# An earlier expert load from another queue, and a later second count and scatter

### What does this kernel compute?

```python
x = x + jnp.tanh(g_xattn[2]) * _L2_xattn_ref(_layernorm(x, axis=-1), ctx_2048, L2_xattn_Wq, L2_xattn_Wk, L2_xattn_Wv)
x = x + jnp.tanh(g_ffn[2]) * _L2_ffn_ref(_layernorm(x, axis=-1), L2_ffn_wa, L2_ffn_rg, ...)   # 16 experts, top 2, 2 shared
x = x + jnp.tanh(g_xattn[3]) * _L3_xattn_ref(_layernorm(x, axis=-1), ctx_2048, ctx_2048, L3_xattn_gamma)
x = x + jnp.tanh(g_ffn[3]) * _L3_ffn_ref(_layernorm(x, axis=-1), L3_ffn_gate_weight, ...)     # 16 experts, top 4, 1 shared
```

### What was edited?

The layer 2 experts (three DMAs) are started by ScalarE at its step -3, ahead of which it has no work in this block except a wait for GpSimd's masks; before, SyncE started them behind all the row loads. In layer 3 the second count moves from step 15 to step 16, and GpSimd's scatters are shared out otherwise (4, 6, 6, 20 in steps 12 to 15 become 6, 6, 24 in steps 13 to 15), always at the end of a step.

```diff
--- before.py
+++ after.py
@@ -764,7 +764,6 @@
                     if b >= 2:
                         sp.wait_ge(row_added, 4 * (b - 1))
                     sp.dma_start(rows[:, b % 2], of_token[:, b]).then_inc(ready[b % 2], 16)
-                load_experts(sp, 2)
 
             @block.gpsimd
             def _(pool):
@@ -1000,6 +999,8 @@
 
                 act.wait_ge(mask_ready, 7)
                 for b in iterations:
+                    if b == -3:
+                        load_experts(act, 2)
                     for n in range(N):
                         if there(b):
                             exps(b, *divmod(n, G))
@@ -1192,8 +1193,8 @@
                                for i, (n, t) in enumerate(((2 * NB, NB), (2, 2), (2, 2), (2, 2))))
             router = small["l3_router"]
             groups = ((0, FIRST), (FIRST, LAST))
-            count_in = (11, 15)
-            scatter_in = {12: 4, 13: 6, 14: 6, 15: 20}
+            count_in = (11, 16)
+            scatter_in = {13: 6, 14: 6, 15: 24}
             gf = carve([P, 1])
             head_mean = carve([P, NB, 2])
             guess = carve([P, 2])
@@ -1341,10 +1342,6 @@
                                             ).then_inc(scattered, 16)
 
                 sent = itertools.product(range(LAST), range(4))
-                def send(b):
-                    for t, i in itertools.islice(sent, scatter_in.get(b, 0)):
-                        scatter(t, i)
-
                 for b in range(NB + 3):
                     if there(b):
                         if b >= 2:
@@ -1355,14 +1352,12 @@
                         queries_side(b)
                     if there(b - 3) and b - 3 < OWN_ROOTS:
                         roots(b - 3)
-                    if b < 13:
-                        send(b)
                     if b + 3 < NB:
                         head_factors(b + 3)
                     if POOLED <= b + 4 < NB:
                         head_join(b + 4)
-                    if b >= 13:
-                        send(b)
+                    for t, i in itertools.islice(sent, scatter_in.get(b, 0)):
+                        scatter(t, i)
 
             @block.tensor
             def _(pe):
```

### What does the profiler show before the change?

How to read it: one execution, slowest core, us unless ns; L and a number is a source line. 1 busy time by engine, 2 the same in 40 slices (tenths; PEclk the granted TensorE clock), 3 DMA queues, 4 the chain that set the end, 5 groups by cost and what they waited for, 6 DMA issues and landing times. The chain is left out here.

```text
span 1287.8 us, 25581 instructions
## 1 busy us (share of the span) xinstructions
PE 1082.7 (84%) x7222; PEld 797.4 (62%) x7223; DVE 757.9 (59%) x2790; ACT 493.4 (38%) x1309; POOL 604.1 (47%) x958
## 2 busy tenths in 40 slices
PE   4568799999999993999997899957987876899970
PEld 4355688877777772566656666634554545688860
DVE  6767444244444445687753654457778775555547
ACT  0046222113333330566653234423665552244430
POOL 5551017723333335555562514444664675455550
PEclk9998599999999996899997999977998986899995
DMA  9778973213333333111500234440000622366648
GB/s 391 227 249 279 340 233 110 105 54 104 106 108 108 108 95 114 50 54 66 220 35 26 81 84 133 136 157 16 2 2 2 251 89 84 112 165 165 165 119 320
DMA packets 92302, 169.46 MB, mean 132 GB/s; under 512 B 11102, under 2 KB 70750, under 8 KB 91230
## 3 DMA queue, kind: packets, MB, share of 16 engines
q1 hardware_dynamic: 72825, 114.71, 28.8%
q0 software_dynamic: 17664, 48.91, 10.5%
q10 hardware_dynamic: 1728, 4.79, 0.9%
HBM read 82.75 MB, written 85.61 MB: 131 GB/s over the span
## 5 line engine op out<-in xcount | busy, mean ns | idle before, releaser
L2230 PE MATMUL bank<-weights,xT 128*128 x832 | 241.4, 413 | 0.2 <-ACT xT L2324 0.2
L2052 POOL DMA_INDIRECT slots_out<-weights,y_rows x128 | 122.4, 956 | 137.4 <-DVE y_rows L2496 92.0
L2046 POOL DMA_INDIRECT slots_in<-xn_wide,row_in x110 | 106.4, 968 | 111.3 <-DMA slots_in<-xs_wide 50.4
L2230 PEld LDWEIGHTS bank<-weights,xT 128*128 128x128 f32 x832 | 143.2, 192 | 24.5 <-issue 0.7
L2052 POOL DMA_INDIRECT slots_out<-pack,y_rows x80 | 76.7, 959 | 145.0 <-DVE y_rows L2496 137.6
L2324 ACT COPY xT<-bank 128x256 f32<-128x256 f32 x208 | 77.4, 372 | 115.9 <-PE bank L2222 115.7
L2141 PE MATMUL bank<-xT,weights 128*128 128x256 f32 x416 | 108.3, 407 | 2.3 <-ACT xT L2288 2.3
L1463 PE MATMUL bank<-ctx,weights 32*128 32x256 f32 x512 | 77.9, 449 | 32.6 <-DVE weights L1619 25.9
L2473 DVE TENSOR_TENSOR weights<-weights,bank 128x128 f32<-128x128 f32 x128 | 36.9, 288 | 101.7 <-ACT weights L2328 101.7
L1536 ACT ACTIVATE weights<-bank 128x512 f32<-128x512 f32 x128 | 72.6, 596 | 62.0 <-PE bank L1471 62.0
L1619 DVE TENSOR_REDUCE weights<-bank 128x2 f32<-128x512 f32 x128 | 85.8, 682 | 15.6 <-PE bank L1463 15.1
(11 more groups left out here) (430 smaller groups left out, 2465.9 us busy)
## 6 DMA issues: line engine op xcount, KB each, us to landing
slots_in<-xs_wide SPq DMA_DIRECT2D x16, 2112.0 KB, 19.0
weights<-slots_in SPq DMA_DIRECT2D x96, 132.0 KB, 2.3
xs_wide<-slots_in SPq DMA_DIRECT2D x72, 132.0 KB, 2.1
weights<-slots_out SPq DMA_DIRECT2D x17, 512.0 KB, 10.4
rows<-slots_out SPq DMA_DIRECT2D x16, 512.0 KB, 3.3
weights<-in_l_gu SPq DMA_DIRECT2D x1, 7040.0 KB
pack<-slots_in SPq DMA_DIRECT2D x40, 132.0 KB, 2.1
weights<-in_l_gu SPq DMA_DIRECT2D x1, 4608.0 KB, 16.5
```

The lines of the kernel that those rows point to most:

```text
L2046: pool.indirect_dma_start(out=slots_in, in_=xn_wide[:, t, :], in_offset=None, out_offset=bass.IndirectOffsetOnAxis(ap=row_in[:, t, i:i + 1 ...
L2052: pool.indirect_dma_start(out=slots_out, in_=y[:, n % U, :], in_offset=None, out_offset=bass.IndirectOffsetOnAxis(ap=y_rows[:, n % U:n % U ...
L2230: last = nc.tensor.matmul(out, xT[:, n.c % 2, c, :], flat(gu_w[:, ds(e, 1), c, :]), start=(c == 0), stop=(c == C - 1 and layer != 2))
```

### How long did it take before?

| quantity | value |
|---|---|
| median of 3 runs | 1289.56 us |
| lowest, highest | 1282.47, 1289.72 us |
| the profiled execution's own time | 1289.56 us |
| its span in the trace | 1287.8 us |
| TensorE busy | 1082.7 us (84%) |
| VectorE busy | 757.9 us (59%) |
| ScalarE busy | 493.4 us (38%) |
| GpSimd busy | 604.1 us (47%) |
| mean granted TensorE clock | 0.921 |

### What was expected?

It saw no gain on the path, only late row loads holding VectorE (+3 us) and later marks holding GpSimd's scatters (+1 us). The +4 us on 1289.56, partly inside run spread, gave 1293 us, range 1284 to 1303.

### What happened to the run time?

Run time went up by 0.58%.

The changed kernel takes 1292.68 us (median of 11 runs, 1290.27 to 1294.87), and the kernel before, timed beside it, 1282.67 us (11 runs, 1281.13 to 1290.03). The ratio is 1.0058, with a 95% interval of 1.0044 to 1.0073: slower by 0.6%, or about 7.4 us. The medians lie 10.0 us apart and the means 7.4 us (1292.56 and 1285.12), since the kernel before spreads over 9 us: five of its 11 runs took 1287.6 us or more. The trace shown ahead of the prediction is of one of these long executions (span 1287.8 us). The profiled execution of the changed kernel has a span of 1292.1 us, so the two traces differ by 4.3 us only.

A forecast was written before the change was run, and what follows sets the result against it.

The forecast's parts named there:

- the +4 us of the sum: Whole kernel: +3 us for late row loads in the 32-head attention and +1 us in the 8-head attention, on 1289.56 us.
- Asking for the experts earlier takes nothing off the path: Second layer's experts: asked for near 610 us, landed by 630, mixture begins near 667, so an earlier request gains nothing.
- the 667 us that had been said for it: Second layer: the time near which the experts' mixture was said to begin, after their landing by 630 us.
- The row loads of batches 2 and 3 run at half speed and come 1 to 3 us late, +3 us in all: 32-head attention's opening: these loads share DMA engines with the experts; each 1 to 3 us late, partly covered; +3 us.
- The strongest way to a slower time: 32-head attention's opening: experts' transfer starves rows for nearly all of 18.6 us, VectorE stands about 14 us; kernel 1307 us.
- the placing leaves step 15 and falls into step 16, +1 us: 8-head attention: VectorE's about 5 us of placing move to step 16, where little else hides them; +1 us.
- Eight scatters wait for the marks, and GpSimd's later end is passed on: 8-head attention's end: marks at about 1064 to 1067 us, scatters of 1.26 us wait, GpSimd ends near 1074 to 1077.

### Why was the prediction right and where it was not?

The time came out at 1292.68 us where 1293 had been said (the sum is 1293.56), and within 1% as forecast. That it came so near is luck. The change costs more than the +4 us of the sum: 7.4 us by the means of 11 runs each, 10.0 us by their medians. And the base was taken as 1289.56 us, a median of three runs that fell high; over 11 runs it is 1282.67. The two errors met.

The main cause of the slowdown is the early load of the second layer's experts. Moved alone, it took 1.0054 of the time before (1.0037 to 1.0071), which is nearly the whole 1.0058. VectorE then stands 9.15 us for the rows of batch 2, where it did not wait at all before. In the trace with both moves this wait is 9.29 us.

- Asking for the experts earlier takes nothing off the path: right. Before, the experts had landed by about 631 us, and the block that wants them opened at 691.6 us; the 667 us that had been said for it, and the 666 us for the end of that attention, were read too early (its last residual add starts at 685.5 us). With the load gone from there, the rest of that attention ran no faster: counted from its first add, VectorE was 8.8 us late behind its two waits and 9.5 us late at its last add.
- The row loads of batches 2 and 3 run at half speed and come 1 to 3 us late, +3 us in all: this step failed in its size, and in the assumption behind it. The two queues did not share by bytes but by packets: 157 packets of up to 37 KB against 154 of at most 4 KB in 9.8 us, so the rows had a seventh of the bytes. Ahead of that, no row packet was seen for 3.3 us after the issue, against about 1 us before. The load of batch 2 landed in 13.1 us instead of about 3.2, and VectorE stood 9.29 and then 0.95 us. With the same load cut into 4 KB packets the rows did get half of the bytes (269 packets against 299 in 5 us). The row load then landed in 7.1 us, the wait was 3.25 us and the kernel took 1.0013 of the time before (0.9998 to 1.0029), which can't be told from no change. That is near the case that the prediction had priced, but for the late start, which it had put at nothing.
- The strongest way to a slower time, rows starved for nearly all of the 18.6 us of the experts' load and a wait of 14 us, was nearer in size (9.29 and 0.95 us) but not right either: from 500 us on the rows moved a packet for each of the experts'. Its 1307 us does not follow from its terms; with 14 us in place of 3 the sum gives 1304.6 us.
- In the 8-head attention, the placing leaves step 15 and falls into step 16, +1 us: the shift is right, the +1 us was not found. Between the residual adds of batches 13, 14 and 15, the first gap shrank from 12.8 to 6.9 us and the second grew from 6.8 to 11.5. That is a gain of 1.2 us against the kernel before, but in the run with the load moved alone, where TensorE's clock was higher in that step (0.78 against 0.50), the second gap was 5.5 us, and against it there is no gain. With this part moved alone the kernel took 0.9995 (0.9973 to 1.0016), so no run tells it from zero.
- Eight scatters wait for the marks, and GpSimd's later end is passed on: they did not wait. The 16 scatters ahead of them in step 15 take 20 us, until 1070.00, and the marks were ready at 1069.15. This attention had begun 6.8 us later; less that, the marks came at 1062.3 us, earlier than the 1064 to 1067 us that were said. GpSimd ended at 1079.82 and the next block opened at 1080.60, 5.6 us later than before.
- Nothing was said of the clock. In the two traces the second mixture is 3.0 us shorter after (215.1 against 218.1 us), since two stretches at 1.2 GHz are shorter or missing. This hid a third of the attention's 9.5 us in that pair of traces. Because the unchanged code shows both patterns, it is no merit of the change.

How much of the 9.5 us comes back on average stays open in part. The ratio says 7.4 us, with an interval from 5.6 to 9.4 (1.0044 and 1.0073 of 1282.67). One pair of traces without that fall of the clock differs in the load alone: with only the count and the scatters moved the span is 1283.1 us, with the load moved too it is 1292.1, 9.0 us more. So most of the wait is paid where the clock does the same in both. The executions of the kernel before with a low clock are long already; they raise its mean, and the ratio falls by it.

### What carries over to other kernels?

Before a bulk load is moved earlier, check that something waits for it where it is. Then look at what small and urgent transfer runs beside it at the new place, and compare the bytes of one packet of each (MB over packets in the queues' rows), since here two busy queues moved about equal numbers of packets and not of bytes. Where the bulk load must run beside such transfers, cut it into packets of their size. Some delay is left even so (3.25 us here), so a place where the small transfers have a step of slack should be better; no run here tried one.

### What did the runs show of the hardware?

- A transfer with 9216 values of 4 bytes contiguous on each partition goes as packets of 37 KB, and one of 4 KB rows on another queue got about one packet for each of them (154 against 157 in 9.8 us): 512 KB took 13.1 us beside them, 7.1 us beside 4 KB packets (269 against 299 in 5 us), and 3.2 us alone. The total rate hardly differed (408 and 418 GB/s).
- A row load issued while the bulk queue was full had its first packet 3.2 us or more after the issue, with packets of 37 KB as with packets of 4 KB, against about 1 us alone. What holds it back was not followed up.
- The stretch from the end of the first attention to the start of the next took 214.4 to 215.1 us in three traces and 217.5 to 218.1 us in three. The only edit in it is the count of one semaphore wait, in the kernel with 4 KB packets. The long ones are those whose first 16 matmuls there took 6.63 to 6.73 us (5.23 to 5.49 us in the others) and in which TensorE fell to 1.2 GHz again behind a wait of 1.86 us, which the others have too (1.85 or 1.86 us). Neither move of the change decides it: the early load is in two short ones and one long one, and in one short one the load is late. In the pair looked at, TensorE's granted clock was 1.00 or 0.83 over 10 us.
